# Cross attention: other slots for turns, tops and output products, and VectorE sums four tiles of the last pass

## The diff under test

Turns of units move one slot later, and with them the add and the normalisation on GpSimd (6 and 7 slots after the start become 7 and 8). The reduction of the maxima (take_top) moves to the head of its slot in VectorE's list. Output products of the two heads of a pass move from 38 and 40 slots to 40 and 41 slots after the pass starts. In the last pass GpSimd sums tiles 0 to 10, VectorE sums tiles 11 to 14 in the other buffer with three additions, and the sum products add the two buffers.

```diff
 def turn_of(u):
-    return start_of(u) + 2 * EVERY - 1 + (EVERY if u < UNITS else 0)
+    return start_of(u) + 2 * EVERY + (EVERY if u < UNITS else 0)
...
-OUT_LATE = 2 * STEPS + 8
+OUT_LATE = 2 * STEPS + 10
...
-        found += [(h, m) for h in pass_at(slot, OUT_LATE + 2 * m) if h < PASSES - 1]
+        found += [(h, m) for h in pass_at(slot, OUT_LATE + m) if h < PASSES - 1]
...
+        LAST, REST = PASSES - 1, 11
...
                 def sum_up(h):
                     wait_bank6("sum", h)
-                    pe.wait_ge(acc_ready, STEPS * (h + 1))
-                    for c in range(4):
-                        last = nc.tensor.matmul(ps[:, 6, c:c + 1], acc[:, h % 2, c * P:(c + 1) * P], ones[:], start=True, stop=True)
+                    if h < LAST:
+                        pe.wait_ge(acc_ready, STEPS * (h + 1))
+                        for c in range(4):
+                            last = nc.tensor.matmul(ps[:, 6, c:c + 1], acc[:, h % 2, c * P:(c + 1) * P], ones[:], start=True, stop=True)
+                    else:
+                        pe.wait_ge(acc_ready, STEPS * h + REST)
+                        pe.wait_ge(rest_ready, STEPS - REST - 1)
+                        for c in range(4):
+                            for part in range(2):
+                                last = nc.tensor.matmul(ps[:, 6, c:c + 1], acc[:, (h + part) % 2, c * P:(c + 1) * P], ones[:],
+                                                        start=(part == 0), stop=(part == 1))
                     last.then_inc(sum_ready, 1)
...
                 def accumulate(step):
+                    if h == LAST and t >= REST:
+                        return
...
-                    for u in units_at(slot, 6):
+                    for u in units_at(slot, 7):
                         add_up(u)
-                    for u in units_at(slot, 7):
+                    for u in units_at(slot, 8):
                         normalise(u)
...
+                def accumulate_rest(step):
+                    h, g, n, t = step_of(step)
+                    r = rows_of(t)
+                    if h < LAST or t <= REST:
+                        return
+                    ve.wait_ge(p_ready, step + 1)
+                    rest = acc[:, (h + 1) % 2, :]
+                    if t == REST + 1:
+                        ve.wait_ge(sum_ready, h)
+                        nc.vector.tensor_tensor(rest, room(step - 1), room(step), ALU.add).then_inc(rest_ready, 1)
+                    else:
+                        ve.wait_ge(rest_ready, t - REST - 1)
+                        nc.vector.tensor_tensor(rest[0:r], rest[0:r], room(step)[0:r], ALU.add).then_inc(rest_ready, 1)
...
                 for slot in SLOTS:
+                    for h in pass_at(slot, TOPS_LATE + 1):
+                        take_top(h)
                     if 0 <= slot - LOWER < ALL:
                         lower(slot - LOWER)
...
-                    for h in pass_at(slot, TOPS_LATE + 1):
-                        take_top(h)
                     if 0 <= slot < ALL:
                         keep_most(slot)
+                    if 0 <= slot - WEIGH < ALL:
+                        accumulate_rest(slot - WEIGH)
```

More of the change, by code:

```diff
@@ L1749, in cross_stream @@
         p_ready, acc_ready, weighed = sem("p_ready"), sem("acc_ready"), sem("weighed")
-        sum_ready, inv_ready = sem("sum_ready"), sem("inv_ready")
+        sum_ready, inv_ready, rest_ready = sem("sum_ready"), sem("inv_ready"), sem("rest_ready")
         att_hi, att_lo, out_ready, added = sem("att_hi"), sem("att_lo"), sem("out_ready"), sem("added")
```

## The program it belongs to

```python
q = rms_norm((draft_hidden @ Wq.T).reshape(bsz, 256, 16, 128), q_norm_w)
kv_in = concatenate([context_hidden, draft_hidden], axis=1)          # 1857 rows
k = rms_norm((kv_in @ Wk.T).reshape(bsz, 1857, 4, 128), k_norm_w)
v = (kv_in @ Wv.T).reshape(bsz, 1857, 4, 128)
q, k = rope(q, draft_position_ids), rope(k, full_position_ids)
scores = einsum('bhqd,bhkd->bhqk', q, repeat(k, 4)) * SCALE
probs = softmax(scores, axis=-1)
attn = einsum('bhqk,bhkd->bhqd', probs, repeat(v, 4))
x = x + attn @ Wo.T
```

## Baseline

| what | before |
|---|---|
| median of 3 runs | 1706.04 us |
| the profiled execution's time, and its span | 1704.56 us, 1702.8 us |
| TensorE matmuls, busy | 1481.1 us (87%) |
| VectorE, busy | 1282.7 us (75%) |
| GpSimd, busy | 1146.3 us (67%) |
| ScalarE, busy | 1029.3 us (60%) |
| first and last sum products (L1993) start | 525.4 us, 1609.8 us |

### Its profile

One profiled execution on the slowest core, in us unless ns is written; L12 is line 12 of the kernel. 1 busy time (PEld: TensorE's weight loads), 2 busy tenths in 40 slices (PEclk: granted clock), 3 DMA queues, 4 the chain that ended last, 5 costly groups with the idle time before them and its releaser, 6 DMA issues. The chain is left out here.

```text
span 1702.8 us, 25942 instructions
## 1 busy us (share of the span) xinstructions
PE 1481.1 (87%) x8215; PEld 854.0 (50%) x8324; DVE 1282.7 (75%) x2578; ACT 1029.3 (60%) x2439; POOL 1146.3 (67%) x1069
## 2 busy tenths in 40 slices
PE   6598696767788998999899999989989999999797
PEld 5476464533444554545455454544545555454354
DVE  7875677868687788777777877877787777778564
ACT  3364564752577667666766666676666666666452
POOL 2363471132568789888878988877898887877642
PEclk9799798879999999999999999999999999999899
DMA  3000920020000001000000000000000000000010
GB/s 99 1 2 2 316 93 25 1 71 0 32 13 1 14 10 43 1 1 1 1 1 13 27 1 1 1 1 1 17 24 1 1 1 1 1 1 1 1 56 26
DMA packets 30944, 38.48 MB, mean 23 GB/s; under 512 B 4948, under 2 KB 26456, under 8 KB 30808
## 3 DMA queue, kind: packets, MB, share of 16 engines
q1 hardware_dynamic: 30808, 36.82, 6.7%
HBM read 35.76 MB, written 1.05 MB: 22 GB/s over the span
## 5 line engine op out<-in xcount | busy, mean ns | idle before, releaser
L2154 POOL TENSOR_TENSOR stream_acc<-stream_acc,stream_weights 128x512 f32<-128x512 f32 (+1 forms) x408 | 528.2, 1295 | 73.0 <-ACT stream_weights L2049 43.9
L1986 PE MATMUL stream_banks<-stream_weights,stream_v 128*128 128x512 f32 (+1 forms) x876 | 452.0, 600 | 0.0
L2043 ACT COPY stream_weights<-stream_banks 128x512 f32<-128x512 f32 (+1 forms) x438 | 257.4, 588 | 291.9 <-PE stream_banks L1954 289.9
L2226 DVE TENSOR_TENSOR stream_most<-stream_most,stream_banks 128x512 f32<-128x512 f32 (+1 forms) x416 | 283.9, 683 | 160.4 <-ACT stream_weights L2043 143.9
L2049 ACT ACTIVATE stream_weights<-stream_weights 128x512 f32<-128x512 f32 (+1 forms) x438 | 278.4, 636 | 43.9 <-DVE stream_weights L2212 43.2
L2212 DVE TENSOR_TENSOR stream_weights<-stream_weights,stream_banks 128x512 f32<-128x512 f32 (+1 forms) x438 | 294.9, 679 | 2.6 <-PE stream_banks L1975 1.2
L2161 POOL TENSOR_TENSOR stream_by_cos<-stream_by_cos,stream_by_sin 128x256 f32<-128x256 f32 x192 | 139.1, 746 | 127.3 <-DVE stream_by_sin L2254 127.1
L1954 PE MATMUL stream_banks<-stream_q_t_lo,stream_k_t_hi 128*128 128x512 bf16 (+1 forms) x478 | 181.2, 379 | 6.5 <-DVE stream_most L2226 1.8
L1954 PE MATMUL stream_banks<-stream_q_t_hi,stream_k_t_lo 128*128 128x512 bf16 (+1 forms) x479 | 181.7, 379 | 0.1
L1954 PE MATMUL stream_banks<-stream_q_t_hi,stream_k_t_hi 128*128 128x512 bf16 (+1 forms) x390 | 148.0, 379 | 10.2 <-DVE stream_most L2226 10.0
L1986 PEld LDWEIGHTS stream_banks<-stream_weights,stream_v 128*128 128x128 f32 (+1 forms) x876 | 139.7, 191 | 22.9 <-issue 5.3
(11 more groups left out here) (439 smaller groups left out, 3056.5 us busy)
## 6 DMA issues: line engine op xcount, KB each, us to landing
memory_raw_t<-in_ctx_t SPq DMA_DIRECT2D x4, 1601.0 KB, 9.0
memory_raw<-in_ctx SPq DMA_DIRECT2D x4, 1536.0 KB
row_ctx_t<-in_ctx_t SPq DMA_DIRECT2D x6, 512.0 KB, 3.6
early_raw<-in_L_xattn_Wq SPq DMA_DIRECT2D x4, 512.0 KB, 3.9
early_raw<-in_L_xattn_Wo SPq DMA_DIRECT2D x4, 512.0 KB, 3.9
row_ctx_t<-in_ctx_t SPq DMA_DIRECT2D x1, 1601.0 KB, 7.0
moe_raw_up<-in_L_ffn_wi SPq DMA_DIRECT2D x6, 256.0 KB, 4.4
model_x<-in_x SPq DMA_DIRECT2D x1, 1024.0 KB, 5.6
```

Of the source, the lines that this page charges most:

```text
L1986: nc.tensor.matmul(ps[:, 2 + n, :], v[0:r, g % 2, t, :], room(step)[0:r], start=(t == 0), stop=(t == KT - 1)).then_inc(weighed, 1)
L2043: nc.scalar.copy(room(step)[0:r], ps[0:r, step % 2, :]).then_inc(copied, 1)
L2154: nc.gpsimd.tensor_tensor(acc[0:r, h % 2, :], acc[0:r, h % 2, :], room(step)[0:r], ALU.add).then_inc(acc_ready, 1)
L2226: nc.vector.tensor_tensor(most[0:r], most[0:r], ps[0:r, step % 2, :], ALU.max).then_inc(maxed, 1)
```

## A guess before measuring

The prediction took TensorE to bound the stage where the change acts: 38 us from removed waits plus 4 us at the end gave 1706 - 42 = 1664 us, rounded up to 1666 us, range 1652 to 1690 us.

## On the chip

The kernel now needs 2.3% less time.

The changed kernel takes 1667.94 us (median of 4 runs, 1665.42 to 1669.80) against 1706.34 us for the kernel before, run beside it (4 runs): a ratio of 0.9773, 95% interval 0.9754 to 0.9792, or 38.4 us less. The profiled execution has a span of 1665.7 us against 1702.8 us.

The account below looks back on a forecast made before the run.

Parts of the forecast that it names:

- TensorE's waits are worth nearly their length: Cross attention: TensorE bounds it, busy 187.86 of 200 us, so removing its few waits saves nearly their whole length.
- The reduction, 21.8 us of waits: Product flattening the maxima waits 21.8 us for VectorE's reduction; at the head of the slot, other TensorE work covers it.
- The turn after the sum, 17.9 us: Turn one slot after the sum waits 17.9 us for the reciprocal; two slots after, it should find bank 6 free.
- the output product after the turn, 12.0 us: Output product one slot after a turn waits 12.0 us for the low part; two slots between should remove it.
- three quarters of the 51.7 us of removed waits: Of three removed TensorE waits, 51.7 us, about 38 us stays gained; VectorE's fuller slot and later dependencies return the rest.
- part of the waits return where the score waits for VectorE's maximum: Removed waits partly return at the next dependency, as on the maximum, where the wait was 8.3 us before the change.
- The last pass, with four of its 15 tiles summed by VectorE, about 4 us: End of stage: GpSimd, with four fewer additions, ends near 1602.7 us; sums start near 1604 us, saving about 4 us.
- four times 1.40 us off 19.64 us: Last pass: GpSimd's 14 additions take 19.64 us, about 1.40 us each; the change leaves it four fewer.
- VectorE's three additions fit beside them: Last pass: VectorE's three additions run beside GpSimd's, so the sums can start when the weighing ends, near 1604 us.
- The term for twice as many sum products: Last sum: adding two buffers takes twice as many products, costing about 1 us more.
- The way to end slower: VectorE's crowded slot delays the maximum; scores wait 0.6 us in each of 96 units, 58 us, time 1710 us; slower: 0.03.
- The 2 us by which the forecast was rounded up: Whole kernel: 1664 us rounded up to 1666 us for what the prediction couldn't see.

## Looking back

### Why the prediction was right

**The main cause.** TensorE is the engine that bounds the cross attention, and the change took away three of its waits on VectorE. Two came from users of the shared bank 6 that stood one slot apart, and one from a short reduction that stood late in VectorE's list. TensorE's waits in the score loop fell by 34.5 us (74.3 to 39.8), and the loop became 35.6 us shorter. The rest is 4.1 us at the end of the stage, from VectorE's share in the last sum. The kernel took 1667.94 us in place of 1706.34 us. Tried alone, the reduction's move, the turns with the output products, and the split of the last sum brought 8.4, 20.5 and 5.2 us, each against the kernel before on its own chip. That is 34.1 of the 38.4 us, and no run tells where the other 4 us lie.

**That TensorE's waits are worth nearly their length: right for the large parts, to within some 4 us.** With the whole change its waits in the loop fell by 34.5 us and the loop by 35.6 us; with the turns and output products moved by 21.4 and 22.3 us; with the reduction moved by 15.2 and 11.8 us. With the output products moved alone it didn't hold so well: 5.8 us less of waits, and a loop 1.9 us shorter. These are single executions.

**The reduction, 21.8 us of waits, removed by a place at the head of VectorE's slot: right, with a return of a third.** Its move left 1.3 of 22.8 us over the loop. Alone it brought only 8.4 us (1696.69 us), and 11.8 us of loop. The product that spreads the maxima now waits 10.1 us for a lowering, up from 2.6 us. VectorE also stands idle at the head of the slot until TensorE has turned the maxima (25.2 us, 22 times), but that doesn't explain what came back. With the lowering put ahead of the reduction the idle time fell to 12.9 us, while the two products waited 12.0 us together in place of 11.4 us, and the kernel took 1666.25 us. Why this third returns stays open.

**The turn after the sum, 17.9 us, and the output product after the turn, 12.0 us, removed by a distance of two slots in place of one: right together, but they are not two independent terms.** Both waits are gone. Output products moved alone brought 1.4 us (1703.68 us), as the turn that then stood one slot after the second of them waited 14.0 us for its output to be added. Together with the turns the move brought 20.5 us (1684.64 us). The turns were never moved alone, so how the 20.5 us divide isn't shown.

**That three quarters of the 51.7 us of removed waits would stay, 38 us: nearly right in size (35.6 us), missed in place.** The share was a guess with no sum behind it. The prediction had part of the waits return where the score waits for VectorE's maximum. That wait stayed (11.8 to 12.3 us). They returned at the spreading product (7.5 us more), at the projection that needs its bank free of the rotation (1.2 to 5.0 us), at the sums (2.6 us) and at the output products (2.1 us).

**The last pass, with four of its 15 tiles summed by VectorE, about 4 us: right.** The split alone took the end of the stage from 35.0 to 30.8 us. The ten additions left to GpSimd took 14.25 us, where four times 1.40 us off 19.64 us had given 14.0 us. That VectorE's three additions fit beside them was nearly so: they took 3.4 us, where three like its shortest (689 ns) would be 2.1 us, and the sums waited 0.46 us for them. The term for twice as many sum products, about 1 us more, was too large: sixteen took 1.92 us, where eight had taken 1.75 us.

**The way to end slower, a crowded slot of VectorE that delays the scores: did not come.** The score's wait for the maximum grew by 0.5 us over the loop, or 1.0 us with that for the first maximum of a pass, not by 0.6 us for each of 96 units. The price given to it also doesn't add up: 58 us on top of the forecast of 1666 us is 1724 us, and not 1710 us, which is about what follows if all of the 51.7 us and the 4 us are taken off first. The 2 us by which the forecast was rounded up, to 1666 us, had no working either.

**GpSimd.** Its wait for the rotation fell from 97.2 to 42.4 us with the whole change, and it waited longer for exponentials instead (68.1 us, from 37.1 us). With its add and normalisation alone put back to their old slots it waited 72.2 us for the rotation, and the kernel took 1665.55 us. So the later slots of these two brought no time.

### What to carry to other kernels

In a pipeline of fixed slots, list the users of a shared bank in order and look for pairs one slot apart. In this kernel one slot was too short where the second had to wait for VectorE to take the first's result: 17.9 us for the turn after the sum, 12.0 us for the output product after the turn. It cost only 2.1 us between the two output products, so read each pair's wait from the trace. Moving one user alone can hand the wait to the next. Put a short reduction that the bounding engine waits for ahead of longer work, but expect part of the wait back at the next product that needs the same engine, here 7.5 of 21.5 us. Waits of an engine that doesn't bound can go without any gain, here the 30 us of GpSimd between 72.2 and 42.4 us.

### What the runs showed of the hardware that was not expected

VectorE's additions with both operands in SBUF had very different lengths. In the changed kernel the three took 1157, 1567 and 689 ns. GpSimd's own additions ended at 1568.92 us; the one of 689 ns began at 1569.6 us, behind them, and the two longer ones began at 1566.6 and 1567.9 us, beside them. Each of these two ended 0.55 us after the GpSimd addition in which it had begun. With the last pass split alone the two later additions, both begun before GpSimd ended at 1606.43 us, took 1566 and 1573 ns and ended 0.54 us after a GpSimd addition. The first took 679 ns, and there the record has GpSimd taking longer:

```profile
1601.14 1.27 POOL L2166 TENSOR_TENSOR stream_acc<-stream_acc,stream_weights 128x512 f32<-128x512 f32 x1
1602.56 2.20 POOL L2166 TENSOR_TENSOR stream_acc<-stream_acc,stream_weights 128x512 f32<-128x512 f32 x1
```

So in all five overlaps at least one of the two engines took longer. The number of rows doesn't explain it: the last addition has 65 rows in place of 128, and took 689 ns in one kernel and over 1560 ns in the other. VectorE's lowerings, with one operand in PSUM, kept to 669 to 690 ns over the whole loop, in which GpSimd was 90% busy (179.84 of 200 us between 900 and 1100 us).

The Trainium skill, SBUF — State Buffer, section "Who interferes with whom", says that a VectorE instruction with two SBUF inputs contends with a GpSimd instruction that reads SBUF. By that section of the Trainium skill, one with at most one SBUF input, outside the 2-port modes, doesn't. By the same section of the Trainium skill the ports that the two engines share are an exclusive lock, and the order of issue decides which of the two blocks. The lengths here agree with the first two statements. For the third, the four long VectorE additions had begun behind GpSimd's, as it would have it; but the one GpSimd addition of 2.20 us had, by the record, also begun first (1602.56 against 1602.95 us), so that one doesn't fit the recorded order. The only addition of VectorE with GpSimd silent is the one of 689 ns, and no run here tried the full three so.
